# A flag read behind the keep, and VectorE's rounds written out

### What does this kernel compute?

```python
def _adj_from_feats(Xa, W1, W2, W3):
    logits = (Xa @ W1) @ W2 @ (Xa @ W3).T
    idx = jnp.argsort(-logits, axis=1)
    vals = jnp.take_along_axis(logits, idx, axis=1)
    csum = jnp.cumsum(jax.nn.softmax(vals, axis=1), axis=1)
    k_i = jnp.sum(csum < 0.9, axis=1) + 1              # smallest set that holds 0.9 of the mass
    keep_sorted = jnp.arange(n)[None, :] < k_i[:, None]
    keep = jnp.take_along_axis(keep_sorted, jnp.argsort(idx, axis=1), axis=1)
    return jax.nn.softmax(jnp.where(keep, logits, -jnp.inf), axis=1)

S = adj + I;  Rf = S / rowsum(S);  Rb = S / colsum(S)[:, None]
for s in range(2):
    A = _adj_from_feats(Xa, W1, W2, W3)
    Xf, Xb, Xa = Rf @ Xf, Rb @ Xb, A @ Xa
    Z = Z + (Xf @ U1[s] + Xb @ U2[s] + Xa @ U3[s])
```

### Which lines change?

The wait for the flag's sum and its conversion become a function of their own, `flag_in`. In the first step it is called right behind `keep`, ahead of the two `split_lo`; the load into a register, the branch and `kept_ready` stay behind them. In the second step the order stays as it was. The loop over rounds 4 to 23 of VectorE is written out in both steps, so that its counts are constants. The loops of the other engines stay.

```diff
-            def settle(s, i, odd):
+            def flag_in(s, i):
 
-                e, win = exps[odd], wins[s][odd]
                 v.drain()
                 v.wait_ge(flags_summed, s * T + i + 1)
                 v.tensor_copy(flag_i[:, :], flag_sum[:, 0:1])
                 v.drain()
+
+            def settle(s, i, odd):
+
+                e, win = exps[odd], wins[s][odd]
                 worst = v.value_load(flag_i[0:1, 0:1], min_val=0, max_val=2 ** 21)
                 with v.If(worst > (0 if s == 0 else 8191)):
...
                         keep(0, odd)
+                        flag_in(0, f)
                         if new:
                             for b in range(2):
                                 split_lo(0, f + 1, b)
                         settle(0, f, odd)
...
                         keep(1, odd)
+                        flag_in(1, f)
                         settle(1, f, odd)
...
-                with loop(v, 2, HALF - 1) as j:
+                for j in range(2, HALF - 1):
                     frame(2 * j, 0, taken=3)
                     frame(2 * j + 1, 1, taken=3)
```

### What did one profiled run look like?

The page is one execution under the profiler, slowest core; times in us unless marked ns, Lnnn a source line. Parts: engine busy times, 40 slices in busy tenths (PEclk is TensorE's granted clock), DMA queues, the critical chain, the costliest instruction groups (busy, mean ns, idle before and its releaser), DMA issues.

```text
span 3164.8 us, 60753 instructions
## 1 busy us (share of the span) xinstructions
PE 2661.7 (84%) x19762; PEld 1946.6 (62%) x19762; DVE 2386.8 (75%) x5879; ACT 1878.4 (59%) x1867; POOL 559.8 (18%) x1159
## 2 busy tenths in 40 slices
PE   4588888888886378989888989888499998999899
PEld 2266666666664145555555555555388887888788
DVE  5688888888875688788888888877777776776555
ACT  4687877778772677777877777873322222333333
POOL 0433333333320112222122222121000000000000
PEclk9799999999987689999999999999799999999999
DMA  4223232232312012222222222234333333544564
GB/s 159 87 92 133 90 122 102 98 126 89 132 71 89 7 48 70 66 75 80 69 80 69 72 69 80 69 80 135 109 118 115 122 118 119 173 162 162 184 213 165
DMA packets 205124, 333.56 MB, mean 105 GB/s; under 512 B 93680, under 2 KB 151792, under 8 KB 205040
## 3 DMA queue, kind: packets, MB, share of 16 engines
q1 hardware_dynamic: 205040, 332.51, 32.0%
HBM read 240.84 MB, written 60.95 MB: 95 GB/s over the span
## 4 chain that ended last, share of the span: by engine, by line
PE 35%; issue 35%; POOLq 8%; ACT 7%; DVE 7%; ACTq 4%; POOL 2%; DVEq 1%; DMA 0%; SPq 0%
PE acc L1623 4%; PE acc L1625 4%; PE acc L1624 4%; ACTq L730 4%; PE acc_z L1623 4%; PE acc_z L1624 4%; PE acc_z L1625 4%; ACT pt L676 3%; PE acc_p L1575 1%; PE acc_p L1577 1%; PE acc_p L1576 1%; POOLq L554 1%; PE acc_p L1628 1%; PE acc_p L1629 1%; PE acc L1628 1%
## 5 line engine op out<-in xcount | busy, mean ns | idle before, releaser
L1623 PE MATMUL acc<-m0h,a_h 128*128 128x257 f16 (+1 forms) x1352 | 376.0, 278 | 34.6 <-issue 28.4
L1575 PE MATMUL acc_p<-m0h,pt 128*128 128x257 f16 x1352 | 380.9, 282 | 0.5 <-ACTq L686 0.5
L1577 PE MATMUL acc_p<-m0h,pt 128*128 128x257 f16 x1352 | 378.0, 280 | 0.0
L1576 PE MATMUL acc_p<-m0l,pt 128*128 128x256 f16 x1352 | 376.5, 278 | 0.0
L1625 PE MATMUL acc<-m0h,a_l 128*128 128x257 f16 (+1 forms) x1352 | 375.7, 278 | 0.0
L1624 PE MATMUL acc<-m0l,a_h 128*128 128x256 f16 x1352 | 373.9, 277 | 0.0
L1623 PE MATMUL acc<-wide,a_h 128*128 128x512 f16 (+1 forms) x1014 | 351.9, 347 | 8.2 <-DVE wide L1413 8.2
L1624 PE MATMUL acc<-wide,a_h 128*128 128x512 f16 (+1 forms) x1014 | 351.3, 346 | 0.0
L1625 PE MATMUL acc<-wide,a_l 128*128 128x512 f16 (+1 forms) x1014 | 350.7, 346 | 0.0
L676 ACT ACTIVATE pt<-acc 128x512 f16<-128x512 f32 (+1 forms) x416 | 225.8, 543 | 166.9 <-PE acc L1552 89.3
L728 ACT ACTIVATE dump<-e,minus_one 128x3327 f16<-128x3327 f32 x104 | 318.9, 3066 | 3.0
(11 more groups left out here) (352 smaller groups left out, 6961.1 us busy)
## 6 DMA issues: line engine op xcount, KB each, us to landing
a<-adj_t SPq DMA_DIRECT2D x104, 832.0 KB, 5.2
pt<-adj_t SPq DMA_DIRECT2D x52, 832.0 KB, 4.4
da_h<-a_h SPq DMA_DIRECT2D x52, 416.0 KB, 2.4
da_l<-a_l SPq DMA_DIRECT2D x52, 416.0 KB, 3.1
a_h<-da_h SPq DMA_DIRECT2D x52, 416.0 KB, 3.2
a_l<-da_l SPq DMA_DIRECT2D x52, 416.0 KB, 3.8
a<-adj_n SPq DMA_DIRECT2D x26, 832.0 KB, 4.4
pt<-adj_n SPq DMA_DIRECT2D x26, 832.0 KB, 4.6
```

The source lines that it names most:

```text
L1575: mm(acc_p[:, 0:D + 1], ph, m0h[:, kt, 0:D + 1], start=kt == 0, stop=False)
L1576: mm(acc_p[:, 0:D], ph, m0l[:, kt, :], start=False, stop=False)
L1577: last = mm(acc_p[:, 0:D + 1], pl, m0h[:, kt, 0:D + 1], start=False, stop=kt == T - 1)
L1623: mm(acc[:, 0:width], wh, mh, start=(pass_no > 1 and kt == 0), stop=False)
```

### What were the times without the change?

| | before |
|---|---|
| median of 3 runs | 3162.1 us |
| profiled execution: its own time / its span | 3166.6 us / 3164.8 us |
| busy over the span: TensorE, VectorE, ScalarE, GpSimd | 84%, 75%, 59%, 18% |
| stretch 300 to 900 us (first step, loop): VectorE, TensorE, ScalarE busy | 496.6, 502.2, 472.6 of 600 us |
| stretch 1200 to 2150 us (second step, loop): VectorE, TensorE, ScalarE busy | 778.0, 848.5, 715.8 of 950 us |
| executed instructions on the page | 60753 |

### Did it help?

The kernel needs nearly the same time, 0.48% less.

The changed kernel took 3149.39 us (median of 6 runs, 3146.33 to 3150.90); the kernel before, measured beside it, took 3163.25 us (median of 6, 3160.05 to 3169.71). The ratio is 0.9952, with a 95% interval of 0.9940 to 0.9965: about 14 us faster. The profiled execution took 3150.3 us, its span is 3147.5 us, against 3164.8 us before.

A forecast was written before the change was run, and what follows sets the result against it. The prediction took VectorE and TensorE as nearly level in the first step, ScalarE and GpSimd as holding the second. Some 4 us from the first (13 times 0.3) and nothing from the second gave 3157 us, between 3138 and 3170.

The forecast's parts named there:

- the hidden branch: First step, VectorE: load and branch run during the last 1.89 us low part; conversion and branch, about 1.5 us a round, vanish.
- little of it sets the end in the first step: First step: VectorE gains about 1 us a round, mostly turned into wait; 13 rounds times 0.3, some 4 us.
- the new wait for the flag: First step, VectorE: waiting for the flag's matmul starts the low parts over 1 us later, ending some 0.6 us later.
- the written-out code gains nothing there: Second step: VectorE waits for GpSimd's level, about 3.3 us each; ScalarE and GpSimd hand that on, so no gain.
- stalls on new code: First step: jumps over the exact path stall on fetching, 2 us over slack in 10 rounds, 3180 us; slower by over 0.2%: 0.16.

### Why was the prediction right, and where it missed?

**The main cause.** Most of the 14 us came from the second step, and there from TensorE's clock. With VectorE's rounds written out in the second step alone, the gain was 10 to 17 us; with only the flag read earlier in the first step, 3 to 9 us. Of the 17.3 us between the two profiled executions, 12.2 us lie in the second step and 4.0 us in the first. Writing out VectorE's rounds cut its lap, the time from the use of a level to its next logits, by 0.2 to 0.4 us; TensorE waits in each round of the second step for these logits to be taken. Before, its clock fell from 2.4 to 1.2 GHz behind that wait in 5 rounds of the loop, after the change in one. Each fall delayed ScalarE by about 1.3 us. The delayed chain then met the writing of the kept weights on VectorE (`keep`), which made GpSimd's next guess about 1.2 us longer. Making VectorE's lap about 0.4 us longer again, with the code still written out, brought 6 falls and took the second step back from 1057 to 1072 us. Making it 1.0 us shorter with the loops kept left no fall in that stretch, and a second step of 1053 us. The rounds themselves hardly changed: two without a fall took 85.0 us before and 84.9 us with the lap 1.0 us shorter, and two with a fall in the first took 87.4 us before.

**Right: the hidden branch.** The prediction said that the load and the branch run behind the low parts. They do: 1.33 us of idle became 0.20 us.

**Right in kind, with luck in the size: little of it sets the end in the first step.** It reckoned 13 rounds at 0.3 us, some 4 us, and nothing in the rounds where VectorE already waited for logits that stand behind TensorE's attention product. Measured: 4.0 us between the first and the last exponentials of the first step, both in the changed kernel and with only the flag read earlier in the first step. VectorE's lap there shrank by 1.5 us, and most of this came back as wait for TensorE's logits (1.26 us in one round). The two kinds of round are there, but what makes them is TensorE's clock, which the prediction didn't name: rounds in which it fell just ahead of the attention product took 33.1 to 33.3 us before and after. The rounds of the other kind were 10 and gave 2.6 us, about 0.26 us each; that the sum still met 4.0 us is luck, as 1.3 us came from the second round of the step alone, which wasn't in it.

**Too careful: the new wait for the flag.** It reckoned low parts that start over 1 us later and end 0.6 us later. In one round of the changed kernel the wait was 0.24 us. Counted from the start of `keep`, the low parts started 0.8 us later in the median of the rounds and ended 0.5 us later. As the rest of VectorE's gain turned into wait for TensorE, this changed nothing in the sum.

**Wrong: "the written-out code gains nothing there".** The second step was taken to be held by ScalarE and GpSimd alone, since VectorE waits for GpSimd's level in each round. The wait is there before and after, in the loop 1.3 us or more. What failed is the step from "VectorE waits" to "VectorE's pace doesn't matter". Its slack lies ahead of its threshold search; at the logits TensorE waits for VectorE, mostly 1.8 to 2.2 us before, and behind such waits its clock fell in 5 rounds. The term for the second step, put at nothing, measured 12.2 us between the profiled executions. The forecast so lay 5 us below the kernel before where 14 us were measured, and the measured time fell within the range of 3138 to 3170 us only because the range was wide.

**Not seen: stalls on new code.** The prediction's strongest way to a slower kernel was that written-out code must be fetched and that the jumps stall on it. The instruction queue q14 on the profile's page did move more, 0.77 MB instead of 0.33 MB, but VectorE's gaps behind the flag's conversion got shorter, 1.31 instead of 1.56 us in the second step. The longest such gap stands in the kernel before, 4.73 us in the first round behind the first step's loop; what it consists of wasn't tested. The Trainium skill, page "Runtime: NRT & Kernel Launch", section "Instruction fetch mechanics", says that a taken branch whose target is outside the pages at hand waits for a fetch. The runs show no such loss from writing the rounds out.

**What the trace leaves open.** The length of TensorE's wait doesn't alone decide whether the clock falls: the kernel before has a wait of 2.16 us at 1508.09 us with the clock up behind it, and one of 1.79 us at 1550.35 us with a fall. With only the second step's rounds written out, the same lap as in the changed kernel gave 3 falls instead of one. With only the flag read earlier in the first step, the second step's code and lap of before gave 9 falls in all instead of 5. So when the step begins may have a part; each count is that of one execution, and this stays open. And 2 of the 12 us aren't assigned to single events.

### What carries over to other kernels?

An engine that waits in every round can still set the pace elsewhere in the round: look at who waits for it, not only at what it waits for. Where TensorE waits near 2 us for a slower engine, read the granted clock behind that wait round by round; a few tenths of a us on the other engine may be worth several times that. A flag that is branched on should be converted early enough that the load and the branch run behind a long instruction: this gave a shorter lap in both steps, and done in the second step alone, with the loops kept, it gave 13 to 27 us.

### What was not expected of the hardware?

TensorE's clock fell behind waits of 1.8 to 2.1 us in some rounds and stayed up in others of the same kernel, so the mean over the second step's loop (granted clock 0.99 before and after, 1200 to 2150 us) hides it; windows of 7 us show 0.76 against 1.00. GpSimd's small operations on at most six columns took 0.49 to 0.72 us instead of 0.20 to 0.23 us while VectorE ran `keep`, whose instructions have two inputs from SBUF. The Trainium skill, page "SBUF — State Buffer", section "Who interferes with whom", says that a VectorE instruction with two SBUF inputs contends with a GpSimd instruction that reads SBUF; this case's trace agrees with that, by those durations.
